# Local attention in a five-phase sequence kernel: the mask laid by VectorE instead of ScalarE, and value tiles, layer-norm deviation and last GELU at other places in the order

**Profiler page.** The page is one execution under the profiler, slowest core; times in us unless marked ns, Lnnn a source line. Parts: engine busy times, 40 slices in busy tenths (PEclk is TensorE's granted clock), DMA queues, the critical chain, the costliest instruction groups (busy, mean ns, idle before and its releaser), DMA issues. The chain is left out here.

```text
span 5846.0 us, 115024 instructions
## 1 busy us (share of the span) xinstructions
PE 5154.8 (88%) x35572; PEld 2681.0 (46%) x35572; DVE 3851.1 (66%) x6603; ACT 3889.6 (67%) x6841; POOL 3964.2 (68%) x3460
## 2 busy tenths in 40 slices
PE   6777699999999999999999999999999976777699
PEld 2332355555555555555555555555555532332243
DVE  5777566666666666666666666666666644777665
ACT  5666477777777777777777777777777744666333
POOL 5778677777777777777777777777777733778500
PEclk8999899999999999999999999999999977999899
DMA  0000333343333343334333433333333310000000
GB/s 24 1 1 0 87 95 92 91 102 97 96 90 93 96 101 93 92 91 104 96 85 94 104 97 93 88 92 97 101 93 89 92 38 10 1 1 0 18 6 9
DMA packets 288612, 401.72 MB, mean 69 GB/s; under 512 B 99672, under 2 KB 107340, under 8 KB 288020
## 3 DMA queue, kind: packets, MB, share of 16 engines
q1 hardware_dynamic: 288468, 400.27, 27.2%
HBM read 24.72 MB, written 2.10 MB: 5 GB/s over the span
## 5 line engine op out<-in xcount | busy, mean ns | idle before, releaser
L1430 POOL TENSOR_TENSOR at_qn<-at_t,at_rn 128x512 f32<-128x512 f32 x768 | 976.5, 1292 | 722.0 <-ACT at_rn L1171 678.4
L1313 DVE TENSOR_REDUCE at_mx<-at_bank_s 128x4 f32<-128x384 f32 x768 | 425.6, 554 | 654.4 <-PE at_bank_s L1006 645.3
L1179 ACT ACTIVATE at_pr<-at_sc 128x384 f32<-128x384 f32 x768 | 397.0, 517 | 638.4 <-DVE at_sc L1317 635.9
L1006 PEld LDWEIGHTS at_bank_s<-at_qk 64*64 64x64 f32 x12288 | 541.1, 135 | 588.0 <-issue 588.0
L645 POOL TENSOR_TENSOR s_hc<-s_h,s_csb 128x512 f32<-128x512 f32 x512 | 637.3, 1269 | 233.0 <-DVE s_h L549 206.9
L1324 DVE TENSOR_REDUCE at_den<-at_pr 128x4 f32<-128x384 f32 x768 | 423.2, 551 | 513.1 <-ACT at_pr L1179 509.2
L1437 POOL TENSOR_TENSOR at_pr<-at_pr,at_rden 128x384 f32<-128x384 f32 x768 | 634.2, 826 | 183.5 <-DVE at_rden L1329 179.8
L1006 PE MATMUL at_bank_s<-at_qk 64*64 64x96 f32 x12288 | 690.3, 253 | 3.9 <-DMA at_qk<-at_qn 3.9
L1411 POOL TENSOR_TENSOR at_sq<-at_sq 128x512 f32<-128x512 f32 x384 | 487.0, 1268 | 193.7 <-ACT at_sq L1161 192.1
L1034 PE MATMUL at_bank_o<-at_pT,at_vals 96*64 96x64 f32 x12288 | 542.6, 232 | 71.3 <-ACT at_pT L1193 70.9
L262 PE MATMUL s_bank_y<-s_hc,ident 128*128 128x512 f32 x1024 | 546.4, 661 | 57.1 <-DVE s_y L507 57.1
(11 more groups left out here) (189 smaller groups left out, 9739.9 us busy)
## 6 DMA issues: line engine op xcount, KB each, us to landing
at_qk<-at_qn SPq DMA_DIRECT2D x1536, 128.0 KB, 2.4
at_vals<-at_vtok SPq DMA_DIRECT2D x384, 192.0 KB, 2.5
at_vals<-at_vtok SPq DMA_DIRECT2D x384, 128.0 KB, 2.5
at_vals<-at_vtok SPq DMA_DIRECT2D x288, 64.0 KB, 2.1
at_xs<-xT SPq DMA_DIRECT2D x48, 128.0 KB, 2.3
at_w_qk<-in_at_w_qkv SPq DMA_DIRECT2D x96, 64.0 KB, 2.1
at_fs<-xT SPq DMA_DIRECT2D x48, 128.0 KB, 2.2
at_xs<-xT SPq DMA_DIRECT2D x48, 127.8 KB, 2.3
```

Of the source, the lines that this page charges most:

```text
L1006: mm = pe.matmul(bank_s[f][rows, i * KB:(i + 1) * KB], qk[rows, r, u, 0, LOOK + c:LOOK + c + QB], qk[rows, r, u, 1, c:c + KB], start=False ...
L1430: pool.tensor_tensor(qn[:, j, half, :], t[:, j, 2 * half, :], rn[:, :], ALU.mult)\
```

**Old kernel.**

- time, median of 3 runs: 5839.54 us (5835.68 to 5839.54)
- time of the profiled execution: 5847.83 us
- its span: 5846.0 us
- mean granted clock: 0.946
- TensorE (PE) busy: 5154.8 us, 88%
- VectorE (DVE) busy: 3851.1 us, 66%
- ScalarE (ACT) busy: 3889.6 us, 67%
- GpSimd (POOL) busy: 3964.2 us, 68%

**Task.**

```python
def local_attention(q, k, v):                 # 16 heads of 64, window 32
    ...
    mask = (it < jb) | (it > jb + w) | (jb == -1)
    sim = jnp.einsum('bhwie,bhwje->bhwij', bq, bk2) * QK_SCALE
    sim = jnp.where(mask, -jnp.finfo(sim.dtype).max, sim)
    attn = jax.nn.softmax(sim, -1)
    out = jnp.einsum('bhwij,bhwje->bhwie', attn, bv2)
    ...
def attn_layer(x, Wqkv, qs, ksc, Wo):
    ...
    q = l2norm(q) * qs                        # k alike, then rotary embedding
    ...
    return out @ Wo
def ffn_layer(x, g, bln, W1, b1, W2, b2):
    mu = x.mean(-1, keepdims=True)
    var = ((x - mu) ** 2).mean(-1, keepdims=True)
    xn = (x - mu) / jnp.sqrt(var + 1e-05) * g + bln
    hg = xn @ W1 + b1
    a, gate = jnp.split(hg, 2, -1)
    return a * jax.nn.gelu(gate, approximate=False) @ W2 + b2
```

**Modification.** VectorE lays the mask (a copy of 128x384 elements to PSUM) right after it has subtracted the maximum from the bank, where ScalarE did so after the exponential. In slot 7 the first half's sum comes after the second half's maximum, subtraction and mask. Value tile 3 goes from slot 2, step 1 to slot 3, step 0; tile 7 from slot 6, step 1 to slot 6, step 0. In slot 7 TensorE computes the third gate product after the second transposition, not ahead of it, and ScalarE copies the transposed probabilities ahead of the third GELU. The inverse deviation of the layer norm comes after that copy, and the centred square ahead of the second exponential.

```diff
--- before.py
+++ after.py
@@ -683,7 +683,7 @@
     NORM_SHIFT = 2.0 ** 30
     PASSES = DEPTH * SEQS
     V_TILES = T // P
-    V_AT = {0: {0: 0}, 1: {0: 1}, 2: {0: 2, 1: 3}, 4: {2: 4}, 5: {0: 5, 2: 6}, 6: {1: 7}}
+    V_AT = {0: {0: 0}, 1: {0: 1}, 2: {0: 2}, 3: {0: 3}, 4: {2: 4}, 5: {0: 5, 2: 6}, 6: {0: 7}}
     V_MOVES = 16 * (3 * V_TILES - 1)
     QK_MOVES = 16 * 4
     with ExitStack() as ctx:
@@ -1113,8 +1113,6 @@
                     if h == 7 and e == 0:
                         gate_up(it - 1, 0, it, cur)
                         gate_up(it - 1, 1, it, cur)
-                    if h == 7 and e == 1:
-                        gate_up(it - 1, 2, it, cur)
 
             def body(it, cur, prev, prev2):
                 for h in range(SLOTS):
@@ -1132,6 +1130,8 @@
                     extra(it, h, 1, cur, prev, prev2)
                     if turned:
                         turn(it, h - 4, 1)
+                    if h == 7 and prev:
+                        gate_up(it - 1, 2, it, cur)
                     if cur:
                         norm(it, h, prev)
                     if scored:
@@ -1177,13 +1177,6 @@
                 if pt_ready.positive(it, s - 1):
                     act.wait_ge(pt_ready.sem, pt_ready.at(it, s - 1))
                 act.activation(pr[:, f, :], sc[:, f, :], ACT.Exp, scale=QK_SCALE).then_inc(exp_ready.sem, 1)
-
-            def lay_mask(it, p, f):
-
-                s = 2 * p + f
-                if sub_ready.positive(it, s - 1):
-                    act.wait_ge(sub_ready.sem, sub_ready.at(it, s - 1))
-                act.activation(bank_s[f][:, 0:HALF * KB], mask[:, f, :], ACT.Copy).then_inc(masked.sem, 1)
 
             def copy_turned(it, p, f):
                 s = 2 * p + f
@@ -1243,39 +1236,35 @@
                         square_b(it, h)
                     if h == 7 and prev:
                         act.preload_act_table_set(GELU_SET)
-                        for i in range(HT):
-                            gelu(it - 1, i)
+                        gelu(it - 1, 0)
+                        gelu(it - 1, 1)
+                        if turned:
+                            copy_turned(it, h - 4, 1)
+                        gelu(it - 1, 2)
                         act.preload_act_table_set(EXP_LN_SET)
                     if 0 in v:
                         copy_values(it, v[0])
                     if scored:
                         exponential(it, h - 3, 0)
-                        if cur or h < 2:
-                            lay_mask(it, h - 2, 0)
+                    if 1 in v:
+                        copy_values(it, v[1])
+                    if turned and not (h == 7 and prev):
+                        copy_turned(it, h - 4, 1)
                     if h == 6 and prev:
                         inverse_deviation(it - 1)
-                    if 1 in v:
-                        copy_values(it, v[1])
-                    if turned:
-                        copy_turned(it, h - 4, 1)
                     if cur:
                         inverse_norm(it, h)
+                    if h == 5 and prev:
+                        center_square(it - 1)
                     if scored:
                         exponential(it, h - 3, 1)
-                        if cur or h < 2:
-                            lay_mask(it, h - 2, 1)
                     if 2 in v:
                         copy_values(it, v[2])
-                    if h == 5 and prev:
-                        center_square(it - 1)
                     if h == 6 and prev:
                         add_bias(it - 1)
 
             act.preload_act_table_set(EXP_LN_SET)
             act.wait_ge(zeroed.sem, 5)
-            act.wait_ge(mask_loaded.sem, 16)
-            lay_mask(0, 0, 0)
-            lay_mask(0, 0, 1)
             body(0, True, False, False)
             act.wait_ge(w2_loaded.sem, w2_loaded.at(1, 0))
             body(1, True, True, False)
@@ -1318,6 +1307,13 @@
                                  mx[:, f, :].unsqueeze(2).to_broadcast([P, HALF, KB]), ALU.subtract)\
                   .then_inc(sub_ready.sem, 1)
 
+            def lay_mask(it, p, f):
+
+                s = 2 * p + f
+                if sub_ready.positive(it, s - 1):
+                    ve.wait_ge(sub_ready.sem, sub_ready.at(it, s - 1))
+                ve.tensor_copy(bank_s[f][:, 0:HALF * KB], mask[:, f, :]).then_inc(masked.sem, 1)
+
             def denominator(it, p, f):
                 s = 2 * p + f
                 ve.wait_ge(exp_ready.sem, exp_ready.at(it, s + 1))
@@ -1366,13 +1362,20 @@
                         finish(it - 2, (it + SEQS - 2) % SEQS)
                     if scored:
                         center(it, h - 3, 0)
+                        if cur or h < 2:
+                            lay_mask(it, h - 2, 0)
                     if prev2 and h == 0:
                         gated(it - 2, 1)
                     if prev and h == 5:
                         subtract_mean(it - 1)
                     if scored:
-                        denominator(it, h - 3, 0)
+                        if h < 7:
+                            denominator(it, h - 3, 0)
                         center(it, h - 3, 1)
+                        if cur or h < 2:
+                            lay_mask(it, h - 2, 1)
+                        if h == 7:
+                            denominator(it, h - 3, 0)
                     if prev2 and h == 0:
                         gated(it - 2, 2)
                     if prev and h == 4:
@@ -1391,6 +1394,9 @@
             ve.memset(vals[0:LOOK, 0, :], 0.0).then_inc(zeroed.sem, 1)
             ve.memset(floor[:, 0:1], -NORM_FLOOR)
             ve.memset(floor[:, 1:2], NORM_FLOOR * NORM_SHIFT).then_inc(zeroed.sem, 1)
+            ve.wait_ge(mask_loaded.sem, 16)
+            lay_mask(0, 0, 0)
+            lay_mask(0, 0, 1)
             ve.wait_ge(tables_loaded.sem, 16 * 8)
             ve.nop(nofuse=True)
             body(0, True, False, False)
```

**Forecast.** TensorE was taken as the bound of steady attention; -137 (value copy) - 45 (probability copy) - 95 (clock) + 25 (bias) = -252 us, from 5839.5 to about 5588 us, 8 times in 10 between 5515 and 5700.

**Outcome.** The kernel now needs 3.9% less time.

| | before | after |
|---|---|---|
| time, median | 5839.54 us (5835.68 to 5848.4) | 5614.28 us (5609.16 to 5620.38) |
| span of the profiled execution | 5846.0 us | 5612.1 us |
| mean granted clock | 0.946 | 0.966 |
| PE busy | 5154.8 us | 5032.5 us |
| DVE busy | 3851.1 us | 4228.8 us |

The change makes the kernel faster by 225 us: the ratio is 0.9613, with a 95% interval of 0.9596 to 0.9629. The point of the prediction was 5588 us.

What follows compares the result with a forecast made beforehand.

Steps and rivals of the forecast that it cites:

- What bounds the stage: Steady attention, 3947 us: TensorE is the bound, its waits nearly all on value-tile copies (137.0 us) and a probability copy (68.6 us).
- The waits that go: TensorE's norm and mixing products: all 137.0 us of value-copy waits and about 45 of 68.6 us on the probability copy go.
- The clock: TensorE in steady attention: lower granted clock after the slot 6 wait loses some 150 us, of which 95 us come back.
- The new waits: Slot 7: the layer norm's bias comes later against TensorE, charged at 25 us.
- The mask costs TensorE nothing: VectorE ahead of the first sum: 768 mask copies of about 0.48 us fit in idle gaps of 0.59 us, costing TensorE nothing.
- The other side: Mask copies delay sums, GpSimd's products and transposes: 369 us enter TensorE's chain, about 6000 us; chance of slower 0.05.

**Why the prediction was right in the main and 27 us too deep.**

The kernel took 5614.3 us where 5588 us was predicted, 225 us less than before instead of 252.

**What bounds the stage.** The prediction said that TensorE sets the time of the attention phase, and that two waits make up its idle time: one for the copy of value tiles 3 and 7, and one for a copy of transposed probabilities that stands behind three GELUs. That holds: the changes in TensorE's waits and in its clock add up to 229.4 of the 233.9 us between the two spans. One reading of the change was off: value tile 3 isn't computed a step earlier but two steps later, at the start of the next slot; what it shares with tile 7 is that its copy now stands ahead of the exponential.

**The waits that go.** They were put at 137 us, all of it, and 45 of 68.6 us. Over the whole trace 140.2 and 69.7 us went. The second term was too careful.

**The clock.** The prediction read that the granted clock falls to about half after the 1.87 us gap of slot 6, put the whole loss at 150 us and the return at 95 us. The loss was 117.7 us in the steady attention phase, as the stretch it was read from (0.96) is one where two drops come in every pass, and 3.4 us were left, so 114 us came back. In the sum of the spans that is as much as the 115 us of waits, net.

**The main cause.** TensorE waits less for ScalarE, and its clock no longer drops behind the waits. What each is worth is better read from the passes. The kernel before took 83.4 us for a pass without a drop and 85.4 us for one with a loss of 3.4 us, as the waits that follow a drop are shorter; the kernel after took 80.05 us. By this estimate some 156 us of the gain are waits and some 73 us clock. Experiments bear it out. With the two value tiles moved and nothing else, the waits mostly changed their place (17 us less in all, as the drops in the kernel before had already shortened some of them), and yet the kernel was 139 us faster: its attention phase lost 3.4 us of clock where the kernel before lost 107.5 (900 to 4400 us), and a pass without a drop took 82.0 us. With only the mask moved, the longest gap was 1.4 instead of 1.9 us, no clock was lost, a pass took 83.4 us and the kernel was 69 us faster. With that gap lengthened to 1.94 us by one added activation, 51.2 us of clock were lost again, behind 25 of 41 such gaps; the kernel took 34 us more, most of it the wait itself, as the drops shortened the next wait. The Trainium skill, "TensorE: Matmul & The Clock Gate", section "HAM oscillation — how this bites in real kernels", tells of a kernel whose clock drops again and again behind its waits; the traces here agree, and a stretch of 2 us that lies wholly in such a drop read 0.50, the level of 1.2 GHz.

**The new waits: the step that failed.** The prediction charged 25 us for them, for the layer norm's bias alone. They are 104 us, in three places: 40.4 us for the bias, 42.5 us for a transposition that waits for GpSimd, and 20.7 us for the up product. The bias and the up product come late as soon as TensorE runs ahead: with only the tiles moved their waits rose already by 20.8 and 12.5 us. The wait on GpSimd has another reason, VectorE's order in slot 7, told below.

**Luck in the sum.** The 79 us of new waits that weren't priced were largely made up by other terms that were too small: 28 us more of the two waits went, 9 us of short pauses ahead of the projection went as well, and 19 us more of clock came back. The 27 us by which the forecast was off is what was left of errors two to three times that size.

That no single gap can be priced by itself was shown most plainly by rearranging slot 7 alone: the 69.7 us of waits behind the GELUs went, 79.3 us came in the next slot, and the kernel was 17 us slower.

**The mask costs TensorE nothing: not true of slot 7.** The prediction took the copy at 0.48 us, ScalarE's duration; on VectorE it takes 0.56, and between subtraction and sum VectorE had 0.59 us to spare. In slot 6 it runs beside the exponential and delays the sum by 0.05 us. Slot 7 is another case. Timeline of the kernel after:

```profile
2019.84 0.52 ACT L1179 ACTIVATE at_pr<-at_sc 128x384 f32<-128x384 f32 x1
...
2020.11 0.56 DVE L1306 TENSOR_TENSOR at_sc<-at_bank_s,at_mx 128x384 f32<-128x384 f32 x1
...
2020.70 0.56 DVE L1315 COPY at_bank_s<-at_mask 128x384 f32<-128x384 f32 x1
...
2021.17 0.54 DVE L1320 TENSOR_REDUCE at_den<-at_pr 128x4 f32<-128x384 f32 x1
...
2022.00 0.83 POOL L1443 TENSOR_TENSOR at_pr<-at_pr,at_rden 128x384 f32<-128x384 f32 x1 [3.44 <-DVE at_rden L1325]
...
2022.96 0.64 PE L1016 MATMUL at_bank_t<-ident,at_pr 128*96 128x128 f32 x4 [0.75 <-POOL at_pr L1443]
```

The exponential comes late, behind the GELUs, and ends at 2020.36 us, but the sum starts only at 2021.17 us, as the second half's subtraction and mask are ahead of it on VectorE. These 0.8 us go on to GpSimd and on to TensorE, which waits 0.75 us. With the mask given back to ScalarE this wait fell from 45.1 to 11.7 us over the trace. With only the mask moved, and the first sum still ahead of the second half's work, it was 4.0 us. So it takes the mask together with one of the other moves; the new place of the sum fits the timeline, but wasn't tried alone.

**What the mask is worth.** The prediction gave its move no gain of its own. It is worth 69 us alone (5772.0 us), where the waits rose by 27 us net and the drops of the clock went, and 87 us in the finished kernel (5701.5 us without it). Without it the finished kernel is no faster than the one with only the tiles moved (5702.4 us): the other moves pay only once ScalarE is rid of the mask. With the value tiles moved and the mask left on ScalarE, the turned copy is waited for 146.5 us; in the kernel after, where exponential and turned copy follow each other without the mask, 1.2 us. The parts moved alone give 139 + 69 - 17 = 191 us and together 225.

**The other side.** The prediction's strongest rival said that the mask copies delay the whole chain and lead to 6000 us. It fell with the mask moved alone, which made the kernel 69 us faster.

**What stays open.** Which rule decides whether a gap lowers the clock wasn't settled: with gaps of 1.2 and 1.5 us in slots 6 and 7 the kernel with both tiles moved lost 3.4 us of clock between 900 and 4400 us, and the one with only tile 7 moved, which differs in a gap of 1.08 instead of 0.4 us some 40 us away in the pass, lost 30.7 us. The same gap of 1.49 us in slot 7 was followed by a drop 30 times of 46 in the kernel before, 19 times of 46 with tile 7 moved, and 3 times of 47 with both tiles moved. The new places of the layer norm's deviation and centred square, and of the first sum in slot 7, weren't tried alone, nor the tiles and the mask moved without the rest; the 34 us by which the whole is more than its parts are theirs or come from the parts acting together.

**What to carry to other kernels.**

Where TensorE is over 90% busy, read the granted clock in short stretches behind each of its waits: here 4.4 us of waits in a pass of 85 us, for two copies by ScalarE, had a second cost of 1.6 us a pass, and shortening the longest gap from 1.9 to 1.4 us, with the two others 0.4 us shorter, ended it. Take that cost from passes with and without a drop, not from the clock alone, as the waits behind a drop shrink. Before pricing the removal of a wait, follow every chain that TensorE will meet sooner by that much, and name the next one that ends late, as most of a closed gap can open again a slot later. And work moved to another engine's idle time is free only in the slots where that idle time exists: look at the one slot whose order differs.

**What was not expected of the hardware.**

The drops of the clock come in equal pieces: nearly every one took 1.7 us from TensorE, whether behind the gap of slot 6 or of slot 7, and in the kernel before a pass with a loss of 1.7 us was 1.5 us longer, one with 3.4 us was 1.9 us longer. In the kernel before they became more frequent through the run at the same gaps: none in steady attention before 1050 us, then mostly one or two in a pass with some passes left out, and two in every pass from 2500 us on. Gaps of 1.5 us were followed by drops, in a stretch where TensorE is 94% busy. And a busier TensorE, 968 of 1000 us instead of 943, held full clock from 900 to 4400 us.
